# The context loaded half a batch ahead, layer norm scales on two engines, and norms and their transposes at other steps

## The chip, the cores and the metric

The kernel runs on one NeuronCore of a Trainium2 chip. The core has five engines that each work through their own instructions in order and wait for one another by semaphores: PE (TensorE, matrix products and transposes), ACT (ScalarE), DVE (VectorE), POOL (GpSimd) and SP (SyncE, which here issues transfers). Sixteen DMA engines carry the transfers that SP, ACT and POOL issue. The metric is the device time of one execution in microseconds (us); less is better. Before the change three runs gave a median of 2534.25 us (2531.09 to 2536.18).

## The reference

A decoder layer on 8 batches of 512 rows with 512 columns, and a context of 77 rows for each batch:

```python
x = x + attn(layernorm(x))              # 16 heads, causal; scores from a latent of rank 64
x = x + xattn(layernorm(x), ctx, ctx)   # 16 heads over the 77 rows of the context
x = x + ffn(layernorm(x))               # shared expert + 2 of 8 routed experts
```

with `layernorm(x) = (x - mean) / sqrt(var + 1e-5)` over the 512 columns. In the first line `latent = h @ basis_w.T`, each head's scores are `latent @ M_h @ latent.T / 8`, masked and passed through a softmax, and `y = att @ v`, `y @ o_w.T + o_b`. In the second `Q = q @ Wq.T + bq`, `K` and `V` come from the context, `softmax(Q K.T / sqrt(32)) @ V`, `@ Wo.T + bo`.

## The kernel before

The kernel has two parts. `build_attention` (L89) does both attentions and the three norms and ends about 1525 us into the span; `build_ffn` (L945) does the experts and is not touched by the change.

**Turns and steps.** The attention part is a software pipeline over the batches. `turns` (L338) lays out nine turns, 0 to 8; turns 1 to 6 are a loop with two turns in its body. Turn b does three things at once: the 16 causal heads of batch b ("heads"), everything after the heads for batch b-1 ("rest": output projection, norm 2, cross attention, norm 3, router logits), and what comes ahead of the heads for batch b+1 ("ahead": norm 1, latent, values). Turn 0 has no rest, turn 7 nothing ahead, turn 8 only the rest. In turn 0 four weight matrices are also split, by POOL (`split_later`).

A turn has 64 steps, k = 0 to 63: step k is tile k % 4 (128 query rows) of head k // 4. On every engine a loop over k issues what belongs to the step, so the order of all instructions is fixed by step numbers:

- PE (`body`, L904): `score_tile` of step k, the jobs of step k, then `values_tile` of step k - 6 (`LAG` = 6), that is the product of probabilities and values of six steps before. "Tile -1" is the last tile of the batch before; its values come at step 5, after the step's jobs.
- DVE (L740): the jobs of step k-1 (the low halves of split numbers, projections' additions), the maximum of step k's scores, then `between` (L698), which holds the statistics of the norms.
- ACT (L567): the jobs of step k-1 (the high halves), the two exponentials of step k-1 (`exp_tile`), then single pieces of work that have a step of their own: `loads` at `LOADS_STEP`, the four activations that write the normalised rows `xn` (`normalise`, at `XN2_STEP` and `XN3_STEP`), the stores of `x2`, `xn` and `xT`.
- POOL (L465): the low half of the probabilities of step k-1 (`split_probs`), then the biases on `x_res`, `scale_of` for the norms and `normalise_input` for norm 1.
- SP (L407): the transpose of the probabilities of every step, one DMA each, as soon as POOL has split them (`transpose_probs`, L398).

**Jobs.** A job is a product or a set of transposes on PE into one of three `job_bank`s, copied away by ACT (high half) and DVE (low half). `REST_STEPS` and `AHEAD_STEPS` (L50 to L73) say at which step each job stands: `x1T`, `x2T` and `x3T` are the transposes of the normalised rows of norms 1, 2 and 3 (four each), `ctxT` those of the context, `k` and `cv` its keys and values, `yT` the transposes of the heads' output, `o` its projection, `q`, `cs`, `cpT`, `cy`, `y2T`, `xo` the cross attention, `left` the first factor of a head's scores. Jobs `left` 1 to 15 are put by `jobs_of` (L290) into the emptiest of four steps. PE may write a bank only when DVE has finished the job three before (`bank_free`, L333).

**A norm.** DVE makes `bn_stats` and `bn_aggr` of each of four tiles (`moments_of`, L613). POOL's `scale_of` (L418) makes from the moments two numbers for each row in four short operations one after the other: variance + eps, power -1/2, mean times it, times -1. Norm 1 is then applied in place on `x_in` by POOL (L433), norms 2 and 3 by ACT from `x_res` into `xn` (L532). PE's transposes of a norm wait for all four tiles.

**Loads of a turn.** ACT issues three at step 1: the next batch's `x_in`, the last batch's `x_res` (each 1 MB) and the context of the last batch (L565, 154 KB), for which PE's job `ctxT` waits at step 2.

```python
for k in range(H * TT):
    values = t.heads if k >= LAG else t.rest
    ...
    if t.heads:
        score_tile(t, k)
    for j in t.steps.get(k, []):
        job(t, *j)
    if k > 0 and values:
        values_tile(t, k - LAG)
```

## Time and profile before

| | |
|---|---|
| median of 3 runs | 2534.25 us (2531.09 to 2536.18) |
| profiled execution | 2527.7 us, span 2525.9 us |
| PE busy | 2055.6 us, 81% of the span |
| DVE, ACT, POOL busy | 1182.7, 1045.1, 974.2 us |
| mean granted clock of PE | 0.91 |
| transposes of probabilities (SP) | 512 |
| loads of the context (ACT) | 8, of 154 KB |

The profile is one execution. Its digits show 40 slices of the span: a 9 is busy 90% or more. "PEclk" is the clock that TensorE was granted, in tenths of full speed, which is 2.4 GHz; half of it is 1.2 GHz. In a timeline a row gives the start from the span's beginning, the length, the engine, the line, what is written and read, the shape, how many instructions are merged (x4), and in brackets how long the engine was idle before it and what ended that.

### The profile page before, as it was taken

The numbers are of one execution on the slowest core, as the hardware profiler recorded it, in microseconds if no ns is written. First come the engines' busy times: TensorE is split into PE (matmuls) and PEld (weight loads), VectorE is DVE, ScalarE is ACT, GpSimd is POOL, SyncE is SP. The second block draws the span as 40 slices with busy tenths as digits, with TensorE's granted clock in tenths as the row PEclk, the third lists the DMA queues.
The fourth block names the chain that finished last, engine by engine and source line by source line (L and its number), as shares of the span: only waits on it lengthen the run. The fifth ranks groups of instructions, "written<-read, shape, count | busy, mean of one in ns | idle before, by whom it ended". The sixth has DMA issues, their size and how long they took to land. (4 is left out here: it accounts for less than half of the span.)

```text
span 2525.9 us, 47874 instructions
## 1 busy us (share of the span) xinstructions
PE 2055.6 (81%) x15882; PEld 1168.0 (46%) x15883; DVE 1182.7 (47%) x2414; ACT 1045.1 (41%) x2024; POOL 974.2 (39%) x1012
## 2 busy tenths in 40 slices
PE   4668867868778688688776662999999989999997
PEld 2334544545545455445444441444444445555553
DVE  4446756646657467567575444223222233333332
ACT  4655646646656556556565221211111122222221
POOL 3854344333343353343343105756500114444442
PEclk9779979979979889889898875999999999999999
DMA  6443352452533723633535019133311124545454
GB/s 185 82 115 58 69 144 55 98 110 60 117 90 61 151 57 68 146 57 70 127 66 127 13 51 156 51 117 117 117 50 50 50 96 77 90 84 88 86 86 60
DMA packets 425594, 224.52 MB, mean 89 GB/s; under 512 B 373688, under 2 KB 373688, under 8 KB 423328
## 3 DMA queue, kind: packets, MB, share of 16 engines
q1 hardware_dynamic: 385440, 128.16, 24.6%
q0 software_dynamic: 21712, 51.46, 10.4%
q10 hardware_dynamic: 18224, 42.16, 5.0%
q8 instruction: 116, 1.90, 0.3%
q14 instruction: 102, 0.84, 0.1%
HBM read 84.98 MB, written 52.83 MB: 55 GB/s over the span
## 5 line engine op out<-in xcount | busy, mean ns | idle before, releaser
L456 POOL TENSOR_TENSOR probs<-probs 128x128 f16<-128x128 f32 (+3 forms) x512 | 404.4, 793 | 778.8 <-ACT probs L554 772.8
L552 ACT ACTIVATE probs<-score_bank,neg_max 128x128 f32<-128x128 f32 (+3 forms) x512 | 269.4, 526 | 198.7 <-DVE neg_max L717 185.2
L717 DVE TENSOR_REDUCE neg_max<-score_bank 128x1 f32<-128x128 f32 (+3 forms) x512 | 242.7, 479 | 68.2 <-PE score_bank L887 63.7
L554 ACT ACTIVATE probs<-score_bank,neg_max 128x128 f16<-128x128 f32 (+3 forms) x512 | 270.6, 528 | 0.0
L1563 PE MATMUL ffn_bank<-experts,w 128*128 x576 | 219.1, 380 | 4.2 <-DVE w L1502 2.6
L1319 PE MATMUL ffn_bank<-experts,w 128*128 128x512 f16 x512 | 195.0, 381 | 31.4 <-PEq L1044 31.4
L1564 PE MATMUL ffn_bank<-experts,w 128*128 x576 | 218.9, 380 | 0.0
L1565 PE MATMUL ffn_bank<-experts,w 128*128 x576 | 218.8, 380 | 0.0
L1440 POOL DMA_INDIRECT out<-w,rows x72 | 113.6, 1578 | 243.9 <-DVE w L1518 212.6
L1254 ACT ACTIVATE gate<-ffn_bank 128x512 f32<-128x512 f32 x64 | 38.2, 597 | 385.8 <-PE ffn_bank L1321 376.8
L1320 PE MATMUL ffn_bank<-experts,w 128*128 128x512 f16 x512 | 195.1, 381 | 0.0
L1321 PE MATMUL ffn_bank<-experts,w 128*128 128x512 f16 x512 | 195.0, 381 | 0.0
L899 PE MATMUL y_bank<-values_of,probsT 128*128 128x33 f16 x1280 | 157.1, 184 | 39.0 <-DMA probsT<-probs 28.6
L885 PE MATMUL score_bank<-latents,left 128*128 128x128 f16 (+3 forms) x512 | 165.3, 324 | 25.1 <-ACT probs L554 17.8
L1470 ACT ACTIVATE w<-ffn_bank 128x512 f16<-128x512 f32 x72 | 43.0, 597 | 315.9 <-PE ffn_bank L1553 315.9
L886 PE MATMUL score_bank<-latents,left 128*128 128x128 f16 (+3 forms) x512 | 169.6, 331 | 0.0
L1283 DVE SCALAR_TENSOR_TENSOR gate<-ffn_bank,gate 128x512 f32<-128x512 f32 x64 | 44.3, 692 | 256.4 <-PE ffn_bank L1321 256.4
L899 PEld LDWEIGHTS y_bank<-values_of,probsT 128*128 128x128 f16 x1280 | 120.3, 101 | 91.3 <-DMA probsT<-probs 40.6
L901 PE MATMUL y_bank<-values_of,probsT 128*128 128x33 f16 x1280 | 151.8, 180 | 6.7 <-issue 6.7
L900 PE MATMUL y_bank<-values_of,probsT 128*128 128x32 f16 x1280 | 151.6, 180 | 0.0
L791 PE MATMUL job_bank<-ident,xn 128*128 128x128 f32 x384 | 80.1, 375 | 82.0 <-ACT xn L532 76.0
L1509 DVE TENSOR_TENSOR w<-ffn_bank,w 128x512 f16<-128x512 f32 x72 | 49.8, 692 | 200.4 <-ACT w L1470 200.4
(276 smaller groups left out, 5193.8 us busy)
## 6 DMA issues: line engine op xcount, KB each, us to landing
experts<-in_ew POOLq DMA_DIRECT2D x13, 1024.0 KB, 6.0
probsT<-probs SPq DMA_TRANSPOSE x512, 2.6
x_res<-in_x ACTq DMA_DIRECT2D x8, 1024.0 KB, 10.7
x<-x_res ACTq DMA_DIRECT2D x8, 1024.0 KB, 4.5
xn<-xn ACTq DMA_DIRECT2D x8, 1024.0 KB, 4.9
xn_transposed<-xT ACTq DMA_DIRECT2D x8, 1024.0 KB, 5.8
experts<-xn_transposed SPq DMA_DIRECT2D x8, 1024.0 KB, 5.0
experts<-x SPq DMA_DIRECT2D x8, 1024.0 KB, 5.7
```

Source lines behind the costliest of these rows:

```text
L456: nc.gpsimd.tensor_tensor(low_of(probs16, j), probs_of(j), high_of(probs16, j), ALU.subtract).then_inc(probs_low, 1)
L552: nc.scalar.activation(probs_of(k).rearrange("p n t -> p (n t)"), src, ACT.Exp, bias=bias, scale=1.0).then_inc(exp_done, 1)
L554: nc.scalar.activation(high_of(probs16, k).rearrange("p n t -> p (n t)"), src, ACT.Exp, bias=bias, scale=1.0).then_inc(exp_done, 1)
L717: nc.vector.tensor_reduce(neg_max[:, k % STEPS:k % STEPS + 1], score_bank[k % BANKS][:, 0:n], AX_X, ALU.max, negate=True).then_inc(max_don ...
L886: nc.tensor.matmul(out[:, 0:n], lhs, t.latent[:, 1, 0:n], start=False, stop=False)
L899: nc.tensor.matmul(out, ph, values[:, 0, u, h % H, :], start=(u == 0), stop=False)
L1319: nc.tensor.matmul(out_bank, w[:, 0, c, fs], xt(0, c), start=(c == 0), stop=False)
L1320: nc.tensor.matmul(out_bank, w[:, 0, c, fs], xt(1, c), start=False, stop=False)
L1321: last = nc.tensor.matmul(out_bank, w[:, 1, c, fs], xt(0, c), start=False, stop=(c == KT - 1))
L1563: nc.tensor.matmul(bank_[:], lhs[:, 0, c], w(0, c), start=(c == 0), stop=False)
L1564: nc.tensor.matmul(bank_[:], lhs[:, 0, c], w(1, c), start=False, stop=False)
L1565: last = nc.tensor.matmul(bank_[:], lhs[:, 1, c], w(0, c), start=False, stop=(c == KT - 1))
```

## The change

It has four pieces.

1. **Context.** The load of the context leaves `loads` and becomes `load_context`, called at step 25 (`CONTEXT_STEP`) of the turn before the one that uses it, that is 40 steps earlier. It waits for the turn's own `ctxT` (the last reader of the buffer) where there is one.
2. **Scales.** `scale_of` on POOL keeps two operations, the power and one product. Variance + eps and -mean are made on DVE directly behind the last `bn_aggr` of a norm, in the same step. The sign now goes into the mean.
3. **Steps of the norms.** Statistics of norm 1 at steps 4, 5, 8, 9 in place of 7 to 10; its scale at 10 (11), its application at 10, 11, 11, 12 (12, 13, 14, 16), `x1T` at 13, 14, 15, 19 (18, 18, 19, 20). Scale of norm 2 at 13 (14), `xn` of norm 2 at 14 (15), `x2T` at 16, 17, 17, 18 (16, 16, 17, 17), `q` at 20 to 23 (19 to 22). Scale of norm 3 at 56 (57), its `xn` at 57 (58); `x3T` stays at 60.
4. **Biases.** Those on `x_res` one step earlier each.

```diff
@@ -56,8 +56,8 @@
     "cv": (6,),
     "yT": (8, 8, 9, 9),
     "o": (11, 11, 12, 12),
-    "x2T": (16, 16, 17, 17),
-    "q": (19, 20, 21, 22),
+    "x2T": (16, 17, 17, 18),
+    "q": (20, 21, 22, 23),
     "cs": (23, 23, 24, 25, 26, 27, 29, 30, 33, 33, 35, 35, 39, 39, 40, 41),
     "cpT": (27, 28, 29, 30, 32, 32, 34, 35, 38, 38, 40, 42, 44, 44, 45, 46),
     "cy": (29, 32, 34, 37, 40, 43, 46, 49),
@@ -67,7 +67,7 @@
     "logits": (63,)}
 
 AHEAD_STEPS = {
-    "x1T": (18, 18, 19, 20),
+    "x1T": (13, 14, 15, 19),
     "latent": (24,),
     "v": (28, 36, 42, 48),
     "left": (61,)}
@@ -79,11 +79,11 @@
 
 REST, AHEAD_JOBS = by_step(REST_STEPS), by_step(AHEAD_STEPS)
 START_JOBS = [("x1T", c) for c in range(KT)] + [("latent", 0), ("v", 0), ("left", 0), ("v", 1), ("v", 2), ("v", 3)]
-K_LOW_STEP, XN2_STEP, XN3_STEP = 6, 15, 58
-LOADS_STEP, X2_STORE_STEP, XN_STORE_STEP = 1, 57, 60
-RES_BIAS_STEPS, X1_BIAS_STEPS, NORMALISE_STEPS = (7, 8, 9, 10), (20, 21, 22, 23), (12, 13, 14, 16)
-LN2_SCALE_STEP, LN3_SCALE_STEP, LN1_SCALE_STEP = 14, 57, 11
-LN1_STEPS = (7, 8, 9, 10)
+K_LOW_STEP, XN2_STEP, XN3_STEP = 6, 14, 57
+CONTEXT_STEP, LOADS_STEP, X2_STORE_STEP, XN_STORE_STEP = 25, 1, 57, 60
+RES_BIAS_STEPS, X1_BIAS_STEPS, NORMALISE_STEPS = (6, 7, 8, 9), (19, 20, 21, 22), (10, 11, 11, 12)
+LN2_SCALE_STEP, LN3_SCALE_STEP, LN1_SCALE_STEP = 13, 56, 10
+LN1_STEPS = (4, 5, 8, 9)
 
 
 def build_attention(nc, sem, x, ctx_in, weights, rwT, logits, x2_dram, xn_dram, xT_dram):
@@ -217,6 +217,7 @@
         moments = sb("moments", [P, 3, TT, 2], F32)
         rstd = sb("rstd", [P, 3, TT], F32)
         shift = sb("shift", [P, 3, TT], F32)
+        minus_mean = sb("minus_mean", [P, 3, TT], F32)
         x1T = sb("x1T", [P, 2, KT, T], F16)
         xT = sb("xT", [P, 2, KT, T], F16)
 
@@ -248,8 +249,8 @@
         wv_high, wv_low = sem("wv_high"), sem("wv_low")
         x2_stored, xn_stored, xT_stored = sem("x2_stored"), sem("xn_stored"), sem("xT_stored")
 
-        ln_stats, ln_moments, ln_pool, ln_scale, ln_done = (
-            [sem(f"{name}{n + 1}") for n in range(3)] for name in ("ln_stats", "ln_moments", "ln_pool", "ln_scale", "ln_done"))
+        ln_stats, ln_moments, ln_parts, ln_rstd, ln_scale, ln_done = (
+            [sem(f"{name}{n + 1}") for n in range(3)] for name in ("ln_stats", "ln_moments", "ln_parts", "ln_rstd", "ln_scale", "ln_done"))
         ones_set = sem("ones_set")
         dve_waits, pool_waits = sem("dve_waits"), sem("pool_waits")
 
@@ -417,14 +418,10 @@
             def _(pool):
                 def scale_of(n, i):
 
-                    wait_apart(pool, ln_moments[n], i * TT + TT, pool_waits)
-                    nc.gpsimd.tensor_scalar(rstd[:, n], moments[:, n, :, 1], 1.0, EPS, ALU.mult, ALU.add).then_inc(ln_pool[n], 1)
-                    pool.wait_ge(ln_pool[n], i * 3 + 1)
-                    nc.gpsimd.tensor_tensor(rstd[:, n], rstd[:, n], neg_half[:], ALU.pow).then_inc(ln_pool[n], 1)
-                    pool.wait_ge(ln_pool[n], i * 3 + 2)
-                    nc.gpsimd.tensor_tensor(shift[:, n], moments[:, n, :, 0], rstd[:, n], ALU.mult).then_inc(ln_pool[n], 1)
-                    wait_apart(pool, ln_pool[n], i * 3 + 3, pool_waits)
-                    nc.gpsimd.tensor_scalar(shift[:, n], shift[:, n], -1.0, 0.0, ALU.mult, ALU.add).then_inc(ln_scale[n], 1)
+                    pool.wait_ge(ln_parts[n], i * 2 + 2)
+                    nc.gpsimd.tensor_tensor(rstd[:, n], rstd[:, n], neg_half[:], ALU.pow).then_inc(ln_rstd[n], 1)
+                    pool.wait_ge(ln_rstd[n], i + 1)
+                    nc.gpsimd.tensor_tensor(shift[:, n], minus_mean[:, n], rstd[:, n], ALU.mult).then_inc(ln_scale[n], 1)
 
                 def normalise_input(i, tile):
 
@@ -474,7 +471,9 @@
                         if t.ahead and k == LN1_SCALE_STEP:
                             scale_of(0, b + 1)
                         if t.ahead and k in NORMALISE_STEPS:
-                            normalise_input(b + 1, NORMALISE_STEPS.index(k))
+                            for tile in range(TT):
+                                if NORMALISE_STEPS[tile] == k:
+                                    normalise_input(b + 1, tile)
                         if not t.rest and k - 1 in LATER_STEPS:
                             split_later(LATER_STEPS[k - 1])
                         if t.rest and k == LN2_SCALE_STEP:
@@ -561,8 +560,11 @@
                     if t.rest:
                         act.wait_ge(x2_stored, b * 16)
                         act.dma_start(x_res[:], of_batch(x_v, b - 1, "p a c")).then_inc(res_loaded, 16)
-                        act.wait_ge(job_ready, t.jobs)
-                        act.dma_start(ctx_sb[:], of_batch(ctx_in, b - 1, "s c")).then_inc(ctx_loaded, 16)
+
+                def load_context(t):
+                    if t.rest:
+                        act.wait_ge(job_ready, t.done(("ctxT", 0)))
+                    act.dma_start(ctx_sb[:], of_batch(ctx_in, t.b, "s c")).then_inc(ctx_loaded, 16)
 
                 def body(t):
                     b = t.b
@@ -575,6 +577,8 @@
                             exp_tile(t, k - 1)
                         if k == LOADS_STEP:
                             loads(t)
+                        if t.heads and k == CONTEXT_STEP:
+                            load_context(t)
                         if not t.rest and k in LATER_STEPS:
                             name = LATER_STEPS[k]
                             act.wait_ge(w_loaded[name], 16)
@@ -616,6 +620,10 @@
                     for done in ([tile - 1] if tile > 0 else []) + ([tile] if tile == TT - 1 else []):
                         wait_apart(dve, ln_stats[n], i * TT + done + 1, dve_waits)
                         nc.vector.bn_aggr(moments[:, n, done], stats[:, n, done]).then_inc(ln_moments[n], 1)
+                    if tile == TT - 1:
+                        wait_apart(dve, ln_moments[n], i * TT + TT, dve_waits)
+                        nc.vector.tensor_scalar(rstd[:, n], moments[:, n, :, 1], EPS, None, ALU.add).then_inc(ln_parts[n], 1)
+                        nc.vector.tensor_scalar(minus_mean[:, n], moments[:, n, :, 0], -1.0, None, ALU.mult).then_inc(ln_parts[n], 1)
 
                 def cross_scores(src, i):
 
```

Where instructions stand now is shown at three places, all on ACT in turn 1; line numbers of the changed file differ by -1 to +4.

The start of the turn, before: the three loads behind the exponentials of step 0 (`probs`, 128x128), then the copy of `left`.

```order
L560 DMA x_in<-in_x 128x4x512
L562 REGISTER_ALU
L563 ISA
L563 DMA x_res<-in_x 128x4x512
L565 ISA
L565 DMA ctx_sb<-in_ctx 77x512
L500 REGISTER_ALU
L494 ACTIVATE left<-job_bank 128x512
```

And after:

```order
L559 DMA x_in<-in_x 128x4x512
L561 REGISTER_ALU
L562 ISA
L562 DMA x_res<-in_x 128x4x512
L499 REGISTER_ALU
L493 ACTIVATE left<-job_bank 128x512
```

The load of the context is gone here; everything else is in its old order. It now stands at step 25, behind the exponentials of step 24 (128x128):

```order
L551 ACTIVATE probs<-score_bank,neg_max 128x128
L37 ISA
L553 ACTIVATE probs<-score_bank,neg_max 128x128
L567 ISA
L567 DMA ctx_sb<-in_ctx 77x512
L499 REGISTER_ALU
L493 ACTIVATE left<-job_bank 128x512
```

A copy of a `left` is what stands behind it in the queue.

Norm 2, before: the activations that write `xn` behind the exponentials of steps 13 (128x256) and 14 (128x384).

```order
L494 ACTIVATE left<-job_bank 128x512
L550 REGISTER_ALU
L552 ACTIVATE probs<-score_bank,neg_max 128x256
L554 ACTIVATE probs<-score_bank,neg_max 128x256
L550 REGISTER_ALU
L552 ACTIVATE probs<-score_bank,neg_max 128x384
L554 ACTIVATE probs<-score_bank,neg_max 128x384
L532 ACTIVATE xn<-x_res,shift,rstd 128x512 x4
L500 REGISTER_ALU
L494 ACTIVATE left<-job_bank 128x512
L550 REGISTER_ALU
L552 ACTIVATE probs<-score_bank,neg_max 128x512
```

And after (`x1T` are the transposes of norm 1 that have come here from steps 18 and 19):

```order
L493 ACTIVATE x1T<-job_bank 128x512
L499 REGISTER_ALU
L493 ACTIVATE left<-job_bank 128x512
L549 REGISTER_ALU
L551 ACTIVATE probs<-score_bank,neg_max 128x256
L553 ACTIVATE probs<-score_bank,neg_max 128x256
L531 ACTIVATE xn<-x_res,shift,rstd 128x512 x4
L499 REGISTER_ALU
L493 ACTIVATE x1T<-job_bank 128x512
L549 REGISTER_ALU
L551 ACTIVATE probs<-score_bank,neg_max 128x384
L553 ACTIVATE probs<-score_bank,neg_max 128x384
```

The exponentials of step 14 and a copy of `x1T` now stand behind `xn`, another copy of `x1T` ahead of it.

Norm 3, before: `left` 15 and the exponentials of step 57 (128x256) between the store of `x2` and `xn`.

```order
L587 DMA x<-x_res 128x4x512
L500 REGISTER_ALU
L494 ACTIVATE left<-job_bank 128x512
L550 REGISTER_ALU
L552 ACTIVATE probs<-score_bank,neg_max 128x256
L554 ACTIVATE probs<-score_bank,neg_max 128x256
L532 ACTIVATE xn<-x_res,shift,rstd 128x512 x4
```

And after:

```order
L590 REGISTER_ALU
L591 DMA x<-x_res 128x4x512
L531 ACTIVATE xn<-x_res,shift,rstd 128x512 x4
L499 REGISTER_ALU
L493 ACTIVATE left<-job_bank 128x512
L549 REGISTER_ALU
L551 ACTIVATE probs<-score_bank,neg_max 128x256
L553 ACTIVATE probs<-score_bank,neg_max 128x256
```

`xn` has moved ahead of both.

## Rows read from the trace of the kernel before

**Rows 1.** The page: granted clock in 40 slices; a group, busy us, mean ns.
```profile
PEclk9779979979979889889898875999999999999999
...
L552 ACT ACTIVATE probs<-score_bank,neg_max 128x128 f32<-128x128 f32 (+3 forms) x512 | 269.4, 526 | 198.7 <-DVE neg_max L717 185.2
```
**Rows 2.** List of waits of PE: engine, line, releaser, us in total, times, longest.
```profile
PE job_bank L823 <- DMA ctx_sb<-in_ctx: 78.3, 8, 12.1
PE job_bank L791 <- ACT xn L532: 76.0, 16, 7.6
...
PE y_bank L899 <- DMA probsT<-probs: 28.6, 18, 6.6
```
**Rows 3.** Timeline of PE, starts of turns 2 and 3.
```profile
348.05 0.78 PE L823 MATMUL job_bank<-ident,ctx_sb 77*128 77x77 f32 x4 [10.70 <-DMA ctx_sb<-in_ctx]
...
354.07 0.18 PE L899 MATMUL y_bank<-values_of,probsT 128*128 128x33 f16 x1
...
361.40 0.44 PE L791 MATMUL job_bank<-ident,y 128*128 128x128 f32 x2 [1.91 <-DVE c_values L282]
...
537.71 0.18 PE L899 MATMUL y_bank<-values_of,probsT 128*128 128x33 f16 x1
...
540.60 0.66 PE L791 MATMUL job_bank<-ident,y 128*128 128x128 f32 x4 [0.96 <-DVE c_values L282]
```
**Rows 4.** ACT's issues at the start of turn 2; KB and us from issue to landing.
```profile
336.19 0.40 ACTq L560 DMA_DIRECT2D x_in<-in_x  x1
336.83 0.58 ACTq L563 DMA_DIRECT2D x_res<-in_x  x1
...
x_in<-in_x ACTq DMA_DIRECT2D x1, 1024.0 KB, 8.0
x_res<-in_x ACTq DMA_DIRECT2D x1, 1024.0 KB, 10.9
```
**Rows 5.** SP's transposes: tile -1 in turn 2, tile 0 in turn 3, all.
```profile
337.17 2.16 SPq L403 DMA_TRANSPOSE probsT<-probs  x1
probsT<-probs SPq DMA_TRANSPOSE x1, 11.4
...
521.17 1.20 SPq L403 DMA_TRANSPOSE probsT<-probs  x1
probsT<-probs SPq DMA_TRANSPOSE x1, 6.7
...
probsT<-probs SPq DMA_TRANSPOSE x512, 2.6
```
**Rows 6.** Timeline of DVE, steps 5 to 7 of turn 2.
```profile
353.33 0.48 DVE L662 TENSOR_TENSOR k_sum<-job_bank,k_bias 128x308 f32<-128x308 f32 x1 [2.53 <-PE job_bank L775]
...
358.01 2.62 DVE L708 TENSOR_TENSOR k_diag<-k_sum,k_diag 32x308 f16<-32x308 f32 x4
...
361.87 0.68 DVE L615 BATCH_NORM_STATS2 stats<-x_in 128x6 f32<-128x512 f32 x1
```
**Rows 7.** Norm 2 in turn 2: timelines of DVE, POOL and ACT.
```profile
382.10 0.41 DVE L618 BATCH_NORM_AGGREGATE moments<-stats 128x2 f32<-128x6 f32 x2
...
384.04 1.01 POOL L423 TENSOR_TENSOR rstd<-rstd,neg_half 128x4 f32<-128x4 f32 x1
...
385.52 0.20 POOL L427 TENSOR_SCALAR shift<-shift 128x4 f32<-128x4 f32 x1 [0.20 <-POOL shift L425]
...
385.82 2.93 ACT L532 ACTIVATE xn<-x_res,shift,rstd 128x512 f32<-128x512 f32 x4 [0.83 <-POOL shift L427]
```
**Rows 8.** Busy time in a stretch: us, PE, PEld, DVE, ACT, POOL, PEclk, DMA, GB/s.
```profile
387.10:393.90 6.80, 5.01 (x42) 4.62 (x43) 3.31 (x6) 6.01 (x13) 2.32 (x3) 0.50 0.30 67
```
**Rows 9.** Norm 3 in turn 2: timelines of ACT and PE.
```profile
495.25 0.60 ACT L494 ACTIVATE left<-job_bank 128x512 f16<-128x512 f32 x1
...
498.25 2.93 ACT L532 ACTIVATE xn<-x_res,shift,rstd 128x512 f32<-128x512 f32 x4 [0.97 <-POOL shift L427]
...
501.32 0.45 PE L791 MATMUL job_bank<-ident,xn 128*128 128x128 f32 x1 [3.65 <-ACT xn L532]
```

## The prediction

> **What bounds the kernel now.** I read the page first, then the waits of TensorE (PE), then the timelines around its longest waits. The page has PE busy for 81% of a span of 2525.9 us, and a clock that sinks at regular places over the first 60% of it [rows 1]. The first 1525 us are attention: nine turns, in which PE walks through 64 steps in one fixed order. It is held there less by its own work than by a few stops that come back in each turn, and the list of waits ranks them: 78.3 us in 8 stops for the context, 76.0 us in 16 stops for the normalised rows `xn` (norm 2 and norm 3), 28.6 us for transposed probabilities [rows 2]. PE works in order, so each such stop delays every later step.
>
> The largest is the one this change aims at. In turn 2 PE stands from 337.35 to 348.05 before the transposes of the context: 10.70 us [rows 3]. The reader is to see why. ScalarE (ACT) issues the loads of `x_in`, `x_res` and `ctx_sb` in a row; `x_in` is issued at 336.19 and lands 8.0 us later, `x_res` is issued at 336.83 and takes 10.9, and the small context is behind both [rows 4]. Nothing is slow about the context: it is last in the line of 2 MB.
>
> **Part 1: the context half a batch ahead.** One DMA and its wait on ACT move from step 1 to step 25 of the turn before, where ACT has been past `ctxT` for twenty steps, so the new wait is met. 154 KB there delay a transpose of probabilities by well under 1 us, and those have six steps of slack: 0. The wait of 78.3 us is then gone as such. What is late next?
>
> PE goes on through steps 2, 3, 4 and 5. At the end of step 5 it needs the transposed probabilities of tile -1 (the last tile of the batch before). SyncE issued that transpose at 337.17 and it landed 11.4 us later, at 348.5 [rows 5]; over the kernel a transpose takes 2.6 [rows 5]. So it was held up in the same traffic as the context, and PE had no sight of it because it came to it only at 354.07 [rows 3]. With the stop gone this wait is bare: PE passes step 5 at about 348.2 (0.3 less for the missing 154 KB) in place of 354.07: gain 5.8, not 10.7.
>
> From there to step 8, where the second transpose of `y` waited for VectorE (DVE) to finish `c_values` (361.40, [rows 3]): PE still has the product `cv` of step 6, 2.8 us at full clock; the clock is at half, so I take 4.8, up to 353.4; then ACT's copy 0.6 ([rows 9] has one) and DVE's low half 0.7. Second transpose of `y` at 354.8: gain 6.6. DVE could hold it: at step 4 it now waits for `x_in` (norm 1's statistics), which lands at 344.2 [rows 4], then `k_sum`; before, the stretch from `k_sum` (353.33) to the end of `k_diag`'s low half (358.01 + 2.62) took 7.3 [rows 6], so it is through at 344.9 + 7.3 + 0.7 (a second block of statistics) = 352.9, just ahead of `cv`. The new wait on DVE is covered here by PE's own.
>
> Two boundaries are of another kind. At the start of turn 3 tile -1 had landed early, and tile 0 is what comes late: issued 521.17, 6.7 us, so 527.9 [rows 5]. PE needs it at the end of step 6 and used it at 537.71 [rows 3]: up to 9.8 gained; DVE's chain from `x_in` (about 523.3 + 9) puts the second transpose of `y` at 531.5 to 532 against 540.60 [rows 3]: 8.8. Turn 5 is like it with a shorter stop, I take 7.5.
>
> Sum: turns 1, 2, 4 and 6 at 6.3, turn 7 (shorter stop) 5, the last turn 4.5 (it needs tile -1 before `y` is complete), turns 3 and 5 16.3: **-51 us**. Bounds: 78.3 if nothing waits in its place, 32 (8 x 4) if half of what the transposes leave is lost at half clock.
>
> The Trainium skill ("DMA: Bandwidth & Descriptors", section on queues, rings and completion order) says that each DMA engine takes turns between the queues that have work, packet by packet. By that rule a transpose on SyncE's queue would not stand behind 2 MB on ACT's, PE would find tile -1 ready and part 1 would give the whole 78.3 us; the trace has 11.4 us in place of 2.6, so I follow the trace and keep the rule as the first rival.
>
> **Part 2: statistics of norm 1 at steps 4, 5, 8, 9.** One block (0.68 us, row at 361.87 in [rows 6]) leaves the stretch between `cv` and the output projection, where DVE is the one waited for: -0.6 x 7 = **-4**. Bounds 0 and -1.4 each. The bias on `x_res` comes one step earlier on GpSimd (POOL), step 6; `x_res` lands at 347.7, POOL gets there after 348: no wait.
>
> **Part 3: norm 2.** POOL's chain of four becomes two on DVE and two on POOL. Now: moments done at 382.51, the power 384.04 to 385.05, the last operation of the four ends at 385.72, `xn` starts at 385.82 [rows 7]. The first is late because POOL still had a split and a normalise ahead of it; the call moves to step 13, ahead of both. The two short DVE operations are not in the trace; the nearest row is the pair of aggregates, 0.41 for two with their wait [rows 7]; between 0.2 and 0.6, I take 0.4. Then 382.9 + 1.0 + 0.3 + signals: `xn` starts near 384.4, 1.4 earlier. But ACT has one step less behind it. Ahead of `xn` it did exponentials 13 and 14, now only 13, and the copies of `x1T` 1 and 2 also fall behind `xn`. Between the end of `xn` and the last copy of `x2T` there are now two more copies (0.6 each, as the one in [rows 9]) and the exponentials of steps 14 and 17 (two activations a step, 0.53 each on the mean, [rows 1], less for a narrow tile): 1.2 + 1.1 + 0.8 = 3.1 more, 1.4 earlier, so the last `x2T` comes 1.7 later. In the `q` phase PE then no longer has two `x1T` jobs (about 1.7 with copies), but waits out the last `q` (+0.7). Net **+0.7 each, +5**. Bounds: -1.4 each, if PE has enough to do to hide ACT; +3.3 each, if the clock is still at half when `q` starts: it was at half from 387.1 to 393.9, ACT busy for 6.01 of those 6.8 us [rows 8], and one `q` product is 2.6 us at full clock.
>
> **Part 4: norm 3.** Here POOL was already waiting for the moments, so the gain is only the fourth operation with its wait, 0.4: `xn` 497.9 in place of 498.25 [rows 9]. But before, ACT did `left` 15 (0.60, [rows 9]) and the exponentials of step 57 (a narrow tile, 0.9) in the idle time ahead of `xn`; now both stand behind it, and PE's step 60 needs exponential 57 before it may begin the transposes of `xn`, which waited 3.65 [rows 9]. +1.5 - 0.4 = **+1.1 x 7 = +8**. Bounds 0 and +1.5 each. In the last turn nothing stands behind `xn` and both norms give 0.4: -1.
>
> **Part 5: turn 0.** `x1T` 0 moves from step 18 to step 13, and waits for normalise 3, which POOL now does behind the split of the weight `wo`, a long pair of operations. PE stops earlier there and then has five steps to catch up that it had done before: 0, bounds -3 and +3 (the 2.8 us of one step each way). `x1T` in the other turns: normalise is done long before step 13, no wait.
>
> Sum: -51 - 4 + 5 + 8 - 1 = -43. The profiled execution took 2527.7 (span 2525.9), so it would be 2485; the median of the runs shown is 2534.25, 6.5 above, and from it I predict **2491 us**. A difference under 0.2%, 5 us, is one that a measurement of this kernel can't tell from none.
>
> **Rivals.** (a) Transposes do not take the wait's place: with the context away PE's four early steps also let ACT, POOL and SyncE run on, and tile -1 comes in time. For: the transposed data is only 256 KB. Against: 11.4 us [rows 5]. 2534 - 78 - 4 + 5 + 8 - 1 = 2464.
> (b) The forecast holds at the start of a turn, but norm 2 costs its upper bound, since `q` starts at half clock: +3.3 x 7 = 23 in place of 5: 2509. For: `xn`'s gap is followed by half clock in turn after turn [rows 8]. Against: three jobs of `x1T` now fill part of the gap.
> (c) Slower: DVE. It stands at step 4 until `x_in` has landed, and with it the maxima of step 5 on, so that the exponentials, splits and transposes of steps 5 to 8 start no earlier than before and the stop has only changed its engine; part 1 gives 0 and parts 3 and 4 at their upper bounds remain: 2534 - 4 + 23 + 10 = 2563. It decides from the point where `x_in` lands later than some 15 us after its issue; it lands after 8.0 [rows 4].
> (d) The context still stops PE, because the earlier load is not early enough: no, it has 40 steps of 2.8 us (a turn is 179 us, 361.40 to 540.60). Then 2542.
>
> **Chances.** Forecast 0.62, (a) 0.12, (b) 0.19, (c) 0.05, (d) 0.02. The range must hold (b) and (a): 2464 to 2512. Faster 0.92, within 0.2% 0.03 (between (b) and (c)), slower 0.05.
>
> **What would show it.** In the new profile: the wait for `ctx_sb` gone from PE's list; the wait of values for `probsT` up from 28.6 by some 25 to 35 us, at the start of each turn, ended at about the time `x_res` lands; DVE waiting 2 to 3 us for `x_in` at step 4 with no one behind it; `xn` of norm 2 starting 1.4 us sooner after the last output projection but `q` no sooner; x3T's start 1.1 us later after the last `xo`. Wrong: probability transposes that land in 3 us beside the loads (a), or PE's waits for `xn` together well below 60 us with `q` sooner (parts 3 and 4 would then be gains).

## The result

| | before | after |
|---|---|---|
| median | 2531.09 us (9 runs, 2526.43 to 2536.18) | 2517.3 us (9 runs, 2507.19 to 2524.23) |
| ratio | 1 | 0.9941, 95% interval 0.992 to 0.9962 |
| profiled execution, span | 2527.7, 2525.9 | 2513.82, 2512.0 |
| start of the expert part (PE's first `ffn_bank`) | 1530.9 | 1513.8 |

The change gains 0.6%, some 15 us, where 43 were forecast; 2491 and the range 2464 to 2512 both miss. Below, 0.01 of ratio is 25.3 us, and a difference of two ratios is uncertain by some 5 to 8 us.

The waits of PE after, in us, times and longest, beside [rows 2]:

```profile
PE y_bank L907 <- DMA probsT<-probs: 61.2, 29, 5.3
PE score_bank L893 <- DVE left L283: 45.2, 11, 5.9
PE job_bank L799 <- POOL x_in L430: 35.5, 2, 25.4
PE ffn_bank L1327 <- PEq L1052: 34.3, 1, 34.3
PE job_bank L799 <- ACT xn L531: 34.0, 9, 7.2
...
PE job_bank L781 <- DVE yT L283: 18.0, 9, 3.2
```

The wait for the context is gone. The wait for `probsT` has risen from 28.6 to 61.2, by 32.6: the forecast said 25 to 35. The wait for `xn` fell from 76.0 to 34.0, but not for the better: 45.2 us for `left`, for which PE's scores waited 5.2 us before, came in its place. And `o` waits for `yT`, 18.0.

The start of turn 2 (it begins at 341.9), on ACT, SP and PE, beside [rows 3 to 5]. The lines without a start are issues with their us to landing:

```profile
x_in<-in_x ACTq DMA_DIRECT2D x1, 1024.0 KB, 8.2
x_res<-in_x ACTq DMA_DIRECT2D x1, 1024.0 KB, 11.1
...
343.00 2.17 SPq L404 DMA_TRANSPOSE probsT<-probs  x1
probsT<-probs SPq DMA_TRANSPOSE x1, 11.8
...
345.93 0.19 PE L907 MATMUL y_bank<-values_of,probsT 128*128 128x33 f16 x1 [1.60 <-DMA probsT<-probs]
...
354.81 0.21 PE L907 MATMUL y_bank<-values_of,probsT 128*128 128x33 f16 x1 [4.47 <-DMA probsT<-probs]
```

The reader is to see the same stop in a new place: a transpose issued at 343.00 lands at 354.8, 0.2 us behind `x_res`, and PE stands 4.47 us for it instead of 10.70 for the context. It is tile -2 for which PE stands here, one tile sooner than forecast.

Further down in the turn, on DVE, POOL and PE, is what the forecast did not have:

```profile
368.52 1.27 DVE L625 TENSOR_SCALAR rstd<-moments 128x4 f32<-128x4 f32 x1
369.71 0.71 DVE L626 TENSOR_SCALAR minus_mean<-moments 128x4 f32<-128x4 f32 x1
370.33 1.27 DVE L283 SCALAR_TENSOR_TENSOR yT<-job_bank,yT 128x512 f16<-128x512 f32 x2
...
368.51 1.26 POOL L470 TENSOR_TENSOR x_res<-x_res,ob_row 128x512 f32<-128x512 f32 x1
369.72 0.67 POOL L453 TENSOR_TENSOR probs<-probs 128x256 f16<-128x256 f32 x1
...
371.67 0.61 PE L781 MATMUL job_bank<-wo,yT 128*128 128x512 f16 x1 [3.20 <-DVE yT L283]
...
388.27 0.17 DVE L625 TENSOR_SCALAR rstd<-moments 128x4 f32<-128x4 f32 x1
388.35 0.16 DVE L626 TENSOR_SCALAR minus_mean<-moments 128x4 f32<-128x4 f32 x1
```

The two short operations of norm 1 take 1.27 and 0.71 us, each up to about the moment when POOL's operation beside it ends. The same pair in norm 2, with POOL idle, takes 0.17 and 0.16. The low halves of `yT` are queued behind the pair, and PE waits 3.20 for them.

### The profile page after: what moved, and what is told of

Read it like the earlier page. It is cut to its first block and busy times, and to the rows that moved or that the text cites. A ratio compares the mean times of both kernels' runs of the same rounds, so it can differ in the third digit from the quotient of the medians.

```text
span 2512.0 us, 47811 instructions
## 1 busy us (share of the span) xinstructions
PE 2065.9 (82%) x15882; PEld 1161.3 (46%) x15883; DVE 1200.7 (48%) x2462; ACT 1039.3 (41%) x2024; POOL 961.7 (38%) x964
## 5 line engine op out<-in xcount | busy, mean ns | idle before, releaser
L893 PE MATMUL score_bank<-latents,left 128*128 128x128 f16 (+3 forms) x512 | 165.1, 323 | 59.8 <-DVE left L283 45.2
L907 PE MATMUL y_bank<-values_of,probsT 128*128 128x33 f16 x1280 | 156.3, 184 | 70.3 <-DMA probsT<-probs 61.2
L283 DVE SCALAR_TENSOR_TENSOR left<-job_bank,left 64x512 f16<-64x512 f32 x128 | 88.9, 694 | 86.2 <-ACT left L493 83.0
```

The source lines that it names most:

```text
L907: nc.tensor.matmul(out, ph, values[:, 0, u, h % H, :], start=(u == 0), stop=False)
```

## The experiments

First each large piece alone or undone. Medians are in the table at the end of this section. Each ratio is to the kernel before as it ran beside that kernel on the same device; its median there lay between 2526.88 and 2531.09 us.

**The context alone**, on the kernel before: `load_context` and `CONTEXT_STEP = 25`, nothing else.

> The kernel before with one edit of the change: the context is loaded at step 25 of the turn before; steps, norms and engines stay as before. Theory L (the loads hold the transposes): taking 1 MB of context out of the three bulk loads moves the wait, since the transposes of the self-attention issued behind the other two loads still land only when those end; in the trace of after the context's value projection ends only 2.2 to 9.6 us earlier within a turn, 30.0 summed over seven turns. So about 2505 (2498 to 2512), 26 us below before, with PE's wait for x_res gone and its wait for probsT up from 28.6 to about 60. Rival R1 (the context earned its 51 us and the other parts lost 35): 2480. Rival R2 (the context earns nothing by itself): 2531.

Two slips stand in this text: the context is 154 KB and not 1 MB, and the wait that was to go is PE's for the context, not for `x_res`.

Measured: 0.9796 (0.9771 to 0.982), which is -51.6 us. Theory L, by which the moved wait had eaten half of the gain, is wrong; R1 holds, and so does the prediction's -51. In turn 2 of this kernel the transpose issued at 337.18 takes 11.6 and PE stands as forecast, for tile -1. PE's whole wait for `probsT` is 67.6, a rise of 39.0 where the forecast said 25 to 35:

```profile
337.18 2.02 SPq L403 DMA_TRANSPOSE probsT<-probs  x1
probsT<-probs SPq DMA_TRANSPOSE x1, 11.6
...
348.83 0.21 PE L904 MATMUL y_bank<-values_of,probsT 128*128 128x33 f16 x1 [4.00 <-DMA probsT<-probs]
...
PE job_bank L796 <- ACT xn L532: 75.9, 16, 7.6
PE y_bank L904 <- DMA probsT<-probs: 67.6, 28, 7.4
```

I had taken the small distances between the two traces at the start of a turn for what the context is worth, though the other parts were in them.

**All but the context**: the load goes back into `loads`, the rest of the change stands.

> The kernel after with one edit undone: the context is loaded at step 1 of its own turn, as the third of the bulk loads. The rest of the change stands. Theory L with the costs read from the two traces (turn 0 longer by 4.2, norm 3 by 1.0 to 1.1 in each of seven turns, norm 2 about even): 2531 + 4 + 8 = 2543 (2538 to 2549). Rival R1 (the other parts lost 35): 2566. Rival R3 (the other parts are free once the context is as before, because its wait covers what norm 1 loses): 2535 to 2538.

Measured: 1.0143 (1.0125 to 1.016), 36 us slower than before. R1 again. The change is thus two: the context, -52, and everything else, +36.

**Two undone singly in the changed kernel**: norm 1's scale again on POOL alone by four operations; and

```diff
-K_LOW_STEP, XN2_STEP, XN3_STEP = 6, 14, 57
+K_LOW_STEP, XN2_STEP, XN3_STEP = 6, 14, 58
```

> The kernel after with norm 1's scale and shift worked out on GpSimd alone by four operations, as before; norms 2 and 3 keep the new form. Theory N: VectorE's two short operations of norm 1 took 1.27 and 0.71 us where those of norms 2 and 3 took 0.16 and 0.17, and stand ahead of the low halves of yT, for which PE then waited 3.20 us before o with a fall of the clock; without them o starts 1 to 3 us earlier in each of seven turns: 2504 to 2511. Rival R4 (the wait is merely passed on to the next stage, or the four operations on GpSimd delay its x_res bias or split in their turn): 2515 to 2520. Rival R5 (GpSimd's two more operations now hold yT or x1T of the next batch): above 2521.

> The kernel after with norm 3's normalisation on ScalarE at step 58 again instead of 57; everything else stands. Theory M: the step of PE behind the last xo waits for ScalarE's copy of left behind the normalised tiles, 45.2 us in eleven waits, new in after, and norm 3 costs 1.1 us a turn for it: 2509 to 2512. Rival R6 (norm 3's transposes come a microsecond later and their turn ends as late as now): 2516 to 2519. Rival R7 (later by a whole step of PE in seven turns): 2525.

Measured: 0.9869 (0.9851 to 0.9887), 18 us under the changed kernel, and 0.9875 (0.9857 to 0.9893), 17 under it. Theory N holds, and the gain is more than its range had; M holds in its place, but its gain was put at a few us. The wait for `left`, 45.2 in the changed kernel, is off the top of the list with norm 3 at step 58, and that for `xn` is back at 54.1.

**One part at a time, on the context alone** (0.9796): norm 1's part; norm 2's; norm 3's; norm 3's with its rows still at step 58.

> The kernel before with the context loaded half a batch ahead (0.9796 of before, 2476.5 us) and of the rest only norm 1's part: statistics at steps 4, 5, 8, 9, its scale taken at step 10 with two operations on VectorE and two on GpSimd, its biases, normalisation and the transposes of x1 earlier. Norms 2 and 3 stay as before. Theory N (norm 1's part carries most of the loss): read from the two traces, the output projection ends 17 us later summed over turns 1 to 7 and turn 0 is 4.2 us longer: 2493 to 2500. Rival (the prediction's part 2, a gain of 4, turn 0 even): 2473. Rival (each part loses the same): 2488.

> As the kernel with the context alone (2476.5 us), and of the rest only norm 2's part: two operations on VectorE and two on GpSimd at step 13, the normalised rows at step 14, x2T and q a step later. By the prediction's part 3: plus 5, 2482. By the traces of after and of the context alone, where the cross scores start 2.5 us earlier against the end of the output projection, summed over seven turns: 2474. Rival (q at half clock, the prediction's upper bound): plus 23, 2500.

> As the kernel with the context alone (2476.5 us), and of the rest only norm 3's part: its scale at step 56, the normalised rows at step 57. By the prediction's part 4, plus 8 less 1: 2484. By the traces (the transposes of x3 start 7.6 us later in sum and the next turn 2 more): 2486. Rival (the clock falls behind the longer stop, and costs as much again): 2493 to 2496; for it speaks that norm 3's rows at step 58 made the changed kernel some 17 us faster.

> As the kernel with the context alone (2476.5 us), and of norm 3's part the new operations and the scale at step 56, but the normalised rows at step 58 as before. Theory P (it is the step of the normalised rows that costs, and the new form of the scale gains 0.4 us in each turn as the prediction had it): 2473 to 2475. Rival (the two short operations cost VectorE what they save GpSimd): 2477. Rival (they are a loss in themselves, as for norm 1 beside GpSimd): 2480 to 2486.

Measured: 0.9866 (0.985 to 0.9882), +18 us; 0.9781 (0.9763 to 0.9799), -4, not told from nothing; 0.9852 (0.9836 to 0.9867), +14; 0.9788 (0.977 to 0.9806), -2, nothing. So norm 1 and norm 3 carry the loss, norm 2 none of it. For norm 3 it is the step of the rows and not the new scale. Norm 3's part at 2492.7 comes nearest to the rival of its expectation (2493 to 2496, a clock that falls behind the longer stop), but the traces don't show that cause: over the stretch from the last `xo` to the turn's end the mean granted clock is 0.80 to 0.82 in turns 1 to 7, and 0.76 to 0.83 with the context alone. Its profile, the fastest of its four executions, shows the exchange: `xn` down from 75.9 to 50.1, `left` up to 47.1.

```profile
PE job_bank L809 <- ACT xn L541: 50.1, 9, 7.6
PE score_bank L903 <- DVE left L283: 47.1, 15, 5.9
```

Why, the timelines of the changed kernel in turn 2 show (ACT, DVE, PE; beside [rows 9]):

```profile
504.79 2.93 ACT L531 ACTIVATE xn<-x_res,shift,rstd 128x512 f32<-128x512 f32 x4 [2.73 <-POOL shift L424]
507.62 0.57 ACT L493 ACTIVATE left<-job_bank 128x512 f16<-128x512 f32 x1
...
508.23 0.69 DVE L283 SCALAR_TENSOR_TENSOR left<-job_bank,left 64x512 f16<-64x512 f32 x1 [4.52 <-ACT left L493]
...
509.06 0.29 PE L893 MATMUL score_bank<-latents,left 128*128 128x128 f16 x1 [5.95 <-DVE left L283]
509.35 1.92 PE L799 MATMUL job_bank<-ident,xn 128*128 128x128 f32 x8
```

ACT comes to `xn` early, idles 2.73 us for POOL's shift with the copy of `left` queued behind, then works 2.93 on `xn`. PE needs `left` for its next scores and stands 5.95, where before it stood 3.65 for `xn` itself and 1.16 for an exponential ahead of it.

**What is slow in norm 1.** The pair as another kind of operation, in the kernel with norm 1's part alone:

```diff
-nc.vector.tensor_scalar(rstd[:, n], moments[:, n, :, 1], EPS, None, ALU.add)
+nc.vector.scalar_tensor_tensor(rstd[:, n], moments[:, n, :, 1], EPS, moments[:, n, :, 1], ALU.add, ALU.max)
```

> As the kernel with the context and norm 1's part alone (0.9866 of before, 2497 us), with one difference: VectorE's two short operations on 128x4 are of another kind, SCALAR_TENSOR_TENSOR in place of TENSOR_SCALAR, in the same place and with the same results; GpSimd's work is the same. Theory S (a TENSOR_SCALAR on VectorE stands until the operation that runs on GpSimd beside it is over; the SCALAR_TENSOR_TENSOR of yT does not, 1.25 us for two beside GpSimd's x_res): the pair takes under 0.5 us in place of 1.6 to 2.0, o starts some 2 us earlier in each of six turns and the clock falls less: 2478 to 2484. Rival (the pair is late by what it waits for, whatever its kind): durations of 0.9 to 1.3 again and 2497. Rival (the earlier steps of norm 1 cost, not the pair): the pair is short and the time 2490 to 2497.

> The changed kernel whole, with two edits: the two short operations of the norms on VectorE are SCALAR_TENSOR_TENSOR, and norm 3's rows are normalised at step 58. If the two places carry the loss: after stands at 0.9941, norm 3 at step 58 took 0.0066 off it, and norm 1's scale on GpSimd 0.0072: 0.980, 2478 (2472 to 2484). Rival (the two losses overlap, each run showed the same one): 2495.

Measured: 0.9853 (0.9836 to 0.9871), 3 us under norm 1's part alone and inside its interval; the pair is as slow as ever, as its row in this kernel (least, median and largest ns) shows, with that of the kernel with norm 1's part alone below it. The second kernel: 0.9888 (0.9869 to 0.9907), where norm 3 at step 58 without this edit had 0.9875. Theory S is wrong: the kind does not matter.

```profile
L635 DVE SCALAR_TENSOR_TENSOR rstd<-moments x8: 161/871/1279, 18.0 to 1049.6; 128x4 f32<-128x4 f32 x8
```

```profile
L635 DVE TENSOR_SCALAR rstd<-moments x8: 170/1075/1292, 18.4 to 1050.6; 128x4 f32<-128x4 f32 x8
```

Then the pair taken away with the steps kept, and the pair kept with POOL's last bias moved off, to step 10:

```diff
-RES_BIAS_STEPS, X1_BIAS_STEPS, NORMALISE_STEPS = (6, 7, 8, 9), (19, 20, 21, 22), (10, 11, 11, 12)
+RES_BIAS_STEPS, X1_BIAS_STEPS, NORMALISE_STEPS = (6, 7, 8, 10), (19, 20, 21, 22), (10, 11, 11, 12)
```

> The context half a batch ahead and norm 1's new steps, with norm 1's scale worked out by the old four operations on GpSimd: the kernel with norm 1's part alone (0.9866 of before) less the pair on VectorE. Theory V (the pair is the cost, 2 us in each of six turns and the clock that falls behind it): 0.980, 2477 to 2483. Rival (the steps are the cost): 0.986, 2490 to 2497. Rival (half and half, turn 0 with its 2 to 4 us on the side of the steps): 2485 to 2489.

> The kernel with norm 1's part alone (0.9866 of before), with GpSimd's last bias on x_res at step 11 in place of 9, so that it doesn't run beside VectorE's pair. Theory G (the pair stands until the operation on GpSimd beside it is over): the first of the pair takes at most as long as GpSimd's split of that step, 0.4 to 0.9 us, the pair under 1.1 us in place of 2.0, o starts 0.8 to 1 us earlier: 2488 to 2493. Rival (it is slow for a reason of its own): 1.27 and 0.71 us again, 2497. Rival (the bias, later now, holds the output projection): above 2500.

The text above says step 11; the kernel that ran has 10. That is the step at which this bias stood before the change: its fourth piece had put the bias beside the pair.

Measured: 0.9816 (0.98 to 0.9832), so of norm 1's 18 us the pair has 13 and the steps 5, the latter within the uncertainty; and 0.9809 (0.9795 to 0.9823): one step number of an operation on another engine gives back 14 us. Theory G holds in its mechanism and was too low in its price (2488 to 2493 against 2481.9): the first of the pair was to last up to a split, but it is short in all eight places, as its row shows. Below it the output projection's first two tiles, 24 matmuls, in turn 2 with the bias beside the pair and with it apart (PE's row, and the window from that start: us, PE, PEld, DVE, ACT, POOL, granted clock, DMA, GB/s):

```profile
L635 DVE TENSOR_SCALAR rstd<-moments x8: 170/170/171, 18.2 to 1044.7; 128x4 f32<-128x4 f32 x8
```

```profile
364.96 0.61 PE L791 MATMUL job_bank<-wo,yT 128*128 128x512 f16 x1 [3.19 <-DVE yT L283]
...
364.96:373.26 8.30, 8.30 (x31) 3.26 (x32) 1.96 (x5) 2.21 (x4) 5.19 (x7) 0.64 0.37 72
```

```profile
363.57 0.39 PE L791 MATMUL job_bank<-wo,yT 128*128 128x512 f16 x1 [1.54 <-DVE yT L283]
...
363.57:368.93 5.36, 5.36 (x31) 2.52 (x32) 1.96 (x5) 2.21 (x4) 5.07 (x8) 1.00 0.24 50
```

In turn 2, with a wait of 3.19 ahead, the 31 matmuls run at a granted clock of 0.64 and take 8.30 us; with 1.54, at full clock, the same number takes 5.36. So 1.6 us more of waiting came with 2.9 us more of work, 4.6 in all from the start of the wait. It is not so in every turn: in turn 1 of the same kernel, with the bias beside the pair, the wait is as long and the clock stays full.

```profile
194.88 0.39 PE L791 MATMUL job_bank<-wo,yT 128*128 128x512 f16 x1 [3.21 <-DVE yT L283]
...
194.90:200.26 5.36, 5.36 (x31) 2.52 (x32) 1.94 (x5) 2.21 (x4) 4.62 (x7) 1.00 0.31 61
```

Turns 4 and 6 lie between, at 0.86 over the whole projection against 0.78 in turn 2. Over turns 1, 2, 4 and 6 the longer waits make 6.6 us, and the output projection, from its first matmul to the start of its last, is longer by 0.0, 2.9, 1.7 and 1.6, 6.3 in sum: 12.9 of the 14 us. In turns 3 and 5, where the pair takes 1.0 us, the two kernels differ by under 1 us each.

**Does the loss close, and can more be had?** Norms 2 and 3 new with norm 1 old; the changed kernel with the two step numbers only (58 for `xn` of norm 3, 11 for the bias); and each with `x_in` loaded half a batch ahead too:

```diff
+if t.ahead and k == CONTEXT_STEP + 2 and not (isinstance(b, int) and b + 2 >= B):
+    act.wait_ge(job_ready, t.done(("x1T", KT - 1)))
+    act.dma_start(x_in[:], of_batch(x_v, b + 2, "p a c")).then_inc(x_loaded, 16)
```

> The context half a batch ahead, norm 2's part whole, norm 3's new scale with its rows at step 58; norm 1 as before. Norm 2's part alone was at 0.9781 and norm 3's at step 58 at 0.9788, against 0.9796 for the context alone. If they add: 0.977 to 0.978, 2470 to 2474. Rival (neither is a gain and the context alone is as good): 2477.

> As the kernel with norms 2 and 3 new and norm 1 as before, and x_in loaded half a batch ahead as well, at step 27, so that only x_res (1 MB) is loaded at a turn's start; turns 5 and 6 are written out of the loop for it. Theory L (the transposes of probabilities land when the large loads of the turn's start are through): they land some 4 to 5 us earlier, PE's wait for probsT falls from about 65 us to 30, and the clock falls less: 2435 to 2450. Rival (x_res alone holds them as long, or what waits next, yT on VectorE, takes the place): 2462 to 2470. Rival (two more turns of code out of the loop cost code loading): above 2472.

> Norms 2 and 3 new, norm 1 as before (0.9768 of before), with turns 5 and 6 written out of the loop, and x_in at its old place: the control for the kernel with x_in early (0.9713). If x_in early is the gain: 2470 to 2473. If writing the turns out is the gain: 2457 to 2463.

> The changed kernel with two numbers changed: GpSimd's last bias on x_res at step 11 in place of 9, and norm 3's rows on ScalarE at step 58 in place of 57. If these two places carry the loss: 0.9941 less 0.0057 less 0.0066 is 0.982, or from below 0.9796 for the context, 0.0013 for norm 1's other steps, less 0.0015 and 0.0008 for norms 2 and 3, is 0.9786: 0.978 to 0.982, 2473 to 2483. Rival (the losses overlap, or a third one is in it): 0.985 or more, 2490.

> The same with x_in loaded at step 27 of the turn before (turns 5 and 6 out of the loop). With norm 1 old this took 0.0066 off its control. If it adds: 0.972 to 0.975, 2458 to 2465. Rival (with the statistics at steps 4 and 5 the input's early landing frees VectorE as well): below 2455. Rival (norm 1's earlier transposes had covered the same wait): 2473.

| kernel | ratio, 95% interval | median us |
|---|---|---|
| the change | 0.9941 (0.992 to 0.9962) | 2517.3 |
| context alone | 0.9796 (0.9771 to 0.982) | 2476.51 |
| all but the context | 1.0143 (1.0125 to 1.016) | 2563.98 |
| change, norm 1's scale on POOL | 0.9869 (0.9851 to 0.9887) | 2495.86 |
| change, norm 3 at 58 | 0.9875 (0.9857 to 0.9893) | 2495.1 |
| context + norm 1 | 0.9866 (0.985 to 0.9882) | 2496.83 |
| context + norm 2 | 0.9781 (0.9763 to 0.9799) | 2475.85 |
| context + norm 3 | 0.9852 (0.9836 to 0.9867) | 2492.73 |
| context + norm 3 at 58 | 0.9788 (0.977 to 0.9806) | 2476.64 |
| context + norm 1, other kind of pair | 0.9853 (0.9836 to 0.9871) | 2491.88 |
| change, other kind of pair, norm 3 at 58 | 0.9888 (0.9869 to 0.9907) | 2498.96 |
| context + norm 1's steps, no pair | 0.9816 (0.98 to 0.9832) | 2480.01 |
| context + norm 1, bias apart | 0.9809 (0.9795 to 0.9823) | 2481.89 |
| context + norms 2 and 3 at 58 | 0.9768 (0.9754 to 0.9783) | 2471.08 |
| the same, turns 5 and 6 written out | 0.9779 (0.9763 to 0.9794) | 2472.07 |
| the same, and `x_in` early | 0.9713 (0.9693 to 0.9733) | 2459.35 |
| change, bias apart, norm 3 at 58 | 0.9806 (0.9777 to 0.9836) | 2481.97 |
| the same, and `x_in` early | 0.9759 (0.9731 to 0.9787) | 2468.07 |

Norms 2 and 3 new with norm 1 old came at 2471.1, inside the 2470 to 2474 of the two gains added. The changed kernel with two numbers changed is 34 us faster than it is (0.9941 to 0.9806) and stands where the context alone does: the two places carry the loss, within some 8 us. The fastest has `x_in` early, 72 us under the kernel before; its control says that the early input has 17 of them (0.9779 to 0.9713) and the written-out turns nothing. Theory L had 20 to 35, from a wait for `probsT` that falls to about 30 us. That wait did not fall: it is 64.8 us in the control and 70.6 with `x_in` early, so where the 17 us come from stays open. The rows of turn 2, control and then early, show how little sooner a transpose lands: the one issued at about 2 us into the turn lands after 12.3 and after 9.9, though the load of `x_res` beside it falls from 11.9 to 8.4. In the changed kernel with two numbers changed, the early input gives 12 us (0.9806 to 0.9759), under the 2458 to 2465 of its expectation (2468.07), and has no control with the turns written out.

```profile
x_res<-in_x ACTq DMA_DIRECT2D x1, 1024.0 KB, 11.9
...
333.25 2.46 SPq L406 DMA_TRANSPOSE probsT<-probs  x1
probsT<-probs SPq DMA_TRANSPOSE x1, 12.3
```

```profile
x_res<-in_x ACTq DMA_DIRECT2D x1, 1024.0 KB, 8.4
...
334.45 2.34 SPq L406 DMA_TRANSPOSE probsT<-probs  x1
probsT<-probs SPq DMA_TRANSPOSE x1, 9.9
```

## The prediction, step by step

The sum by measurement is -52 for the context, +18 for norm 1, -4 for norm 2 and +14 for norm 3: -24, against -15 for the whole. The 9 between them are within what four differences of this uncertainty leave; part 3 shows a place where norms 1 and 2 do not add.

- **Part 1, the context, -51: right in mechanism and in sum**, -51.6 alone, uncertain by 6. The wait moved on to transposes held beside the loads, and with the context alone they landed when forecast (13.6 us into turn 2, forecast 13.0). That the sum fits so closely is in part luck: by the two traces the stretch from a turn's start to `o` is 43 us shorter over eight turns, 2.4 to 5.1 in turns 1, 2, 4 and 6 where 6.3 was forecast, 8.3 and 7.5 in turns 3 and 5 as forecast, and 6.6 in turn 7 where it was 5. In the changed kernel it is tile -2 and not tile -1 that PE stands for at the longest stop; in the kernel with the context alone it is tile -1, as forecast. Rival (a) fell, and with it what the turn-taking of queues (the Trainium skill, "DMA: Bandwidth & Descriptors", section "Queues, rings and completion order") had been taken to mean for a transpose: beside the loads it took 11.6 and 11.8 us, not 3.
- **Part 2, norm 1, -4: wrong, and the largest miss; it measures +18.** The step that failed is the price and the place of "two short DVE operations". Part 3 put them at 0.2 to 0.6 us for norm 2; in norm 1, where part 2 counted only the statistics, they were left out of the sum, though they stand right ahead of the low halves of `yT`, which PE waits for. The `x_res` bias a step earlier was priced only by its own wait, and it is what the first of the pair stood beside. Beside POOL the pair takes up to 2.0 us, and behind the longer stop `o` ran at a lowered clock in three of four turns. The gain of 0.6 a turn for the moved block did not show in the time either: the steps without the pair are at +5, not told from 0, with the 2 to 4 of part 5 in them.
- **Part 3, norm 2, +5: the mechanism is there, smaller than forecast.** `xn` came 1.4 us earlier after the output projection in turns 1 to 6, as forecast (0.7 in turn 7). Behind `xn`, up to the end of the last copy of `x2T` in turn 2, ACT took 7.3 us in the changed kernel and 5.2 before: 2.1 more, forecast 3.1. `q` starts 0.3 later than before on the mean of turns 1 to 7, forecast 0.7. In the kernel with norm 2's part alone the copies of `x1T` are not behind `xn`; there `q` starts 0.2 to 1.1 sooner in the first six turns, 3.5 in sum, of which 2.1 are left at the last cross score: -4, not told from 0. Set against the kernel with norm 1's part and the bias apart, the one with norms 2 and 3 new as well starts `q` 0.7 later on the mean, 5.2 over seven turns. The parts do not add here: against the context alone the former starts `q` 5.1 sooner over seven turns, norm 2's part alone 3.5 sooner, and both together 0.1 later. In turn 1, first one and then the other, the last matmul of `o` and the first of `q`:

```profile
205.51 0.38 PE L793 MATMUL job_bank<-wo,yT 128*128 128x512 f16 x1
220.11 0.38 PE L791 MATMUL job_bank<-xT,xwq 128*128 128x512 f16 x1
```

```profile
204.56 0.38 PE L783 MATMUL job_bank<-wo,yT 128*128 128x512 f16 x1
220.69 0.39 PE L781 MATMUL job_bank<-xT,xwq 128*128 128x512 f16 x1
```

The times of these two kernels are the same (0.9809 and 0.9806), so no cost of it is shown. Rival (b), 2509, was near the time for another reason: `q` ran at full clock in turns 1 to 7.
- **Part 4, norm 3, +8: the mechanism right, the size not told from what was measured.** `left` queued behind `xn` on ACT is what PE waits for. By the traces the transposes of `xn` start 1.1 us later in each of seven turns, 7.6 together, as forecast, and the stretch from the last `xo` to the turn's end is 8.3 longer in sum (135.4 against 127.1). The medians say 14 for norm 3 alone, uncertain by 7. The 17 for undoing the step is another comparison, with the new scale on both sides: the same stretches make 136.4 and 119.4 there, 17.0.
- **Part 5, turn 0, 0 with bounds of 3:** PE does stop at the first `x1T` behind POOL's split of `wo`, 10.16 us where it had 2.07, and turn 0 is 118.9 us in place of 114.7; kernels with the old norm 1 have 115.0 to 117.3 there. So 2 to 4 us, at the upper bound or over it.
- **Rivals (c) and (d):** DVE waits 3.27 us for `x_in` at step 4 with no one behind it, and the context stops no one. Both fell as argued.

The kernel was faster, but by 15 us and not by 43, since prices on the other side of the sum were too low: -4 for +18, clear of the uncertainty, and +8 for +14, within it. The range had no room for that: its upper end, rival (b), took one cost at its bound and left all others at their middle.

## What to carry to other kernels

An operation's price is that of its neighbours at that place: before moving a short operation onto an engine, look what the engine next door runs at that moment, and what is queued behind. When a large wait is removed beside many small moves, time the large one alone first; here it was worth over three times the whole. And a step of ACT moved ahead of its input takes everything behind it along.

## What the runs showed of the hardware

- **GpSimd holds up some operations of VectorE and not others.** An operation of 4 elements a partition took 1.27 us beside GpSimd's `x_res` bias (1.26) and 0.71 beside its split (0.67), and 0.17 and 0.16 without; a two-input form took as long, 1.279 at most. `yT` (one input in PSUM, one in SBUF) and the statistics (one input) ran beside GpSimd at their usual 1.25 for two and 0.68. The Trainium skill ("SBUF — State Buffer", section "Who interferes with whom") has the rule: VectorE and GpSimd share one pair of ports, held for a whole instruction, and VectorE needs it in a mode that fetches through two ports, which an operation with a scalar can enter, or with two inputs in SBUF while GpSimd reads SBUF. The runs agree in each of these cases; by it the other kind of pair, with its two SBUF inputs, was no way out.
- **A wait of 3 us can cost more than itself.** Behind a wait of 3.19 us in turn 2, PE's output projection ran at a granted clock of 0.64 (its first 31 matmuls, 8.30 us), and behind one of 1.54 at 1.00 (5.36 us). The first is the kernel with norm 1's part alone, the second has the bias apart. In turn 1 of the first it kept 1.00 behind 3.21 us. In turns 1 to 7 of the second, where no wait right ahead of it was over 1.54, it was 1.00 throughout. So this wait alone does not decide it; what else does stays open.
- **A transpose of probabilities issued beside loads on another queue lands late**: in turn 2 it took 11.4 to 12.3 us beside 2 MB, 0.2 to 0.9 us behind the second load, and 9.9 beside 1 MB, 2.3 behind that load. The median of all 512 is 2.6.
